# A convolution-like mixing kernel on eight cores: data transfers tied to TensorE's rounds, x loads in halves, and some stores moved to the next row stage

## The diff under test

Each store of half a chunk, each half of an x chunk (from the second tile on) and each load of factors in a row stage now first waits until TensorE has reached a given round, and no x load waits any more for the one before it to land. In a column stage the DMAs stand 0.68 rounds apart; in a row stage they are spread evenly over 32 rounds. Of the 16 chunks of a tile, 10 (in the first two tiles), 7 (in the third) or 16 (in the last) are stored in its own column stage; the remaining 6 or 9 are stored in the next tile's row stage, between the x loads. What TensorE waits for before a k0 group counts the two halves of a chunk.

```diff
@@ -47,6 +47,9 @@
 MAKES = {4: 1, 8: 2, 12: 3, 16: 4}
 EARLY_CHUNKS = 3
 WARMUPS = 28
+PACE = 0.68
+X_PARTS = 2
+AT_ONCE = (CHUNKS, 7, 10)
 POOL_FROM = (2, 5)
 Q_LAG = 3
 K_LEAD = 2
@@ -242,6 +245,13 @@
         def base_of(tile):
 
             return (tile % 2) * (PAIRS - SHARED_PAIRS)
+
+        def x_parts(tile):
+
+            return X_PARTS if tile else 1
+
+        def x_there(tile, c):
+            return x_loaded[tile % 2][c], sum(16 * x_parts(t) for t in range(tile % 2, tile + 1, 2))
 
         def region(tile, ph):
 
@@ -370,10 +380,8 @@
                 return of[first:first + CHUNK_PAIRS, :, 0, :, :, :].rearrange(
                     "a h (p s) t w -> s (h p) a (t w)", s=LANE_SETS)[lanes]
 
-            def load_x(tile, c, behind=None):
-
-                if behind is not None:
-                    sp.wait_ge(x_loaded[tile % 2][behind], tile // 2 * 16 + 16)
+            def load_x(tile, c, part=0):
+
                 if tile:
                     shift = (base_of(tile) - base_of(tile - 1)) // CHUNK_PAIRS
                     if 0 <= c + shift < CHUNKS:
@@ -383,17 +391,19 @@
                 if tile == 1 and c >= CHUNKS - EARLY_CHUNKS:
                     sp.wait_ge(built["dve"], len(items["dve"]))
                 first = base_of(tile) + c * CHUNK_PAIRS
-                sp.dma_start(outer[:, first:first + CHUNK_PAIRS, :, :].rearrange("p a t w -> p a (t w)"),
-                             strips(x, tile, c)).then_inc(x_loaded[tile % 2][c], 16)
-
-            def store(tile, c):
+                there = outer[:, first:first + CHUNK_PAIRS, :, :].rearrange("p a t w -> p a (t w)")
+                size = CHUNK_PAIRS // x_parts(tile)
+                of = slice(part * size, (part + 1) * size)
+                sp.dma_start(there[:, of], strips(x, tile, c)[:, of]).then_inc(x_loaded[tile % 2][c], 16)
+
+            def store(tile, c, halves=range(HALVES)):
                 first = base_of(tile) + c * CHUNK_PAIRS
                 for n in range(GROUPS):
                     if block_of(tile, "k1", n) // CHUNK_GROUPS == c:
                         last = n
                 sp.wait_ge(*evac_wait((tile, "k1", last)))
                 there = strips(out, tile, c)
-                for half in range(HALVES):
+                for half in halves:
                     h = HALVES - 1 - half
                     sp.dma_start(there[h * HALF:(h + 1) * HALF],
                                  outer[half * HALF:(half + 1) * HALF, first:first + CHUNK_PAIRS, :, :].rearrange(
@@ -436,25 +446,62 @@
 
             free = CHUNKS - SHARED_PAIRS // CHUNK_PAIRS
             own_items = len(items["pool"]) - STEPS * LAYERS
+            def after_round(r):
+
+                sp.wait_ge(multiplied, max(place[group] for group in rounds[min(int(r), len(rounds) - 1)]) + 1)
+
+            late = []
             for tile in range(len(TILES)):
                 coming = list(columns_order(tile + 1))
-                if tile < LAST:
+                at = round_of[tile, "q0", 0] + (K_LEAD + 1 if tile else 0)
+                own = {0: 7, 1: own_items + 3, 2: own_items + 3 + free}.get(tile, len(items["pool"]))
+                last = {0: own_items + 3, 1: own_items + 3 + free}.get(tile, len(items["pool"]))
+                if tile == LAST:
+                    for n, c in enumerate(late):
+                        for half in range(HALVES):
+                            after_round(at + (HALVES * n + half) * GROUPS / (HALVES * len(late)))
+                            store(tile - 1, c, (half,))
+                else:
+                    turns = X_PARTS * free + HALVES * len(late) + min(last - own, free)
+                    turn = GROUPS / turns
+                    for c in late[:2]:
+                        for half in range(HALVES):
+                            after_round(at)
+                            at += turn
+                            store(tile - 1, c, (half,))
                     for n in range(free):
-                        if tile == 0:
-                            load_factors(sp, "pool", 7 + n)
-                        if tile == 1:
-                            load_factors(sp, "pool", own_items + 3 + n)
-                        if tile == 2 and own_items + 3 + free + n < len(items["pool"]):
-                            load_factors(sp, "pool", own_items + 3 + free + n)
-                        load_x(tile + 1, coming[n], coming[n - 1] if n else None)
-                    if tile == 0:
-                        for i in range(7 + free, own_items + 3):
-                            load_factors(sp, "pool", i)
+                        if own + n < last:
+                            after_round(at)
+                            at += turn
+                            load_factors(sp, "pool", own + n)
+                        for part in range(X_PARTS):
+                            after_round(at)
+                            at += turn
+                            load_x(tile + 1, coming[n], part)
+                            if n + 2 < len(late):
+                                after_round(at)
+                                at += turn
+                                store(tile - 1, late[n + 2], (part,))
+                    for i in range(own + free, last):
+                        load_factors(sp, "pool", i)
                 leaving = [block_of(tile, "k1", n) // CHUNK_GROUPS for n in range(0, GROUPS, CHUNK_GROUPS)]
-                for n, c in enumerate(leaving):
-                    store(tile, c)
-                    if n >= 2 and tile < LAST and n - 2 < CHUNKS - free:
-                        load_x(tile + 1, coming[free + n - 2])
+                soon = AT_ONCE[min(LAST - tile, 2)]
+                late = leaving[soon:][::-1]
+                if tile == LAST:
+                    for c in leaving:
+                        store(tile, c)
+                else:
+                    at = round_of[tile, "k1", 0] + 3
+                    for n in range(CHUNKS):
+                        for half in range(HALVES):
+                            if 2 <= n < 2 + CHUNKS - free:
+                                after_round(at)
+                                at += PACE
+                                load_x(tile + 1, coming[free + n - 2], half)
+                            if n < soon:
+                                after_round(at)
+                                at += PACE
+                                store(tile, leaving[n], (half,))
             for c in range(CHUNKS):
                 sp.wait_ge(stored[c], len(TILES) * 32)
 
@@ -614,7 +661,7 @@
                     if before_in_bank[group]:
                         need(*evac_wait(before_in_bank[group]))
                     if ph == "k0" and block_of(*group) % CHUNK_GROUPS == (CHUNK_GROUPS - 1) * backwards(tile, ph):
-                        pe.wait_ge(x_loaded[tile % 2][block_of(*group) // CHUNK_GROUPS], tile // 2 * 16 + 16)
+                        pe.wait_ge(*x_there(tile, block_of(*group) // CHUNK_GROUPS))
                     if ph == "q1":
                         need(*evac_wait((tile, "q0", n)))
                 for j in range(UNITS):
```

## The computation

```python
def layer(x, w, qw1, qw2, kw1, kw2, qdd, kdd):     # x: [B, G, M, T, S], M = 16
    wI = w + jnp.eye(M)
    ret = jnp.einsum('BGMTS,GMN->BGNTS', x, wI)
    hq = jnp.einsum('BGMTS,BTGIM->BGITS', x, qw1)
    ret = ret + jnp.einsum('BGITS,BTGIM->BGMTS', hq, qw2)
    hk = jnp.einsum('BGMTS,BSGIM->BGITS', x, kw1)
    ret = ret + jnp.einsum('BGITS,BSGIM->BGMTS', hk, kw2)
    ret = ret + x * qdd.transpose(0, 2, 3, 1)[:, :, :, :, None]
    ret = ret + x * kdd.transpose(0, 2, 3, 1)[:, :, :, None, :]
    return ret
out = layer(layer(x, first factors), second factors)
```

## Where the time went without the edit

| | |
|---|---|
| median of 3 runs | 398.93 us (396.81 to 400.17) |
| the profiled execution's own time | 398.27 us |
| its span, slowest core | 396.5 us (cores 390.2 to 396.5) |
| TensorE busy (matmul) | 331.7 us, 84% |
| VectorE, ScalarE, GpSimd busy | 66%, 57%, 32% |
| moved by DMA | 78.65 MB, mean 198 GB/s |
| instruction queue (q8) | 67 packets, 1.10 MB |

### One profiled run, no edit

How to read it: one execution, slowest core, us unless ns; L and a number is a source line. 1 busy time by engine, 2 the same in 40 slices (tenths; PEclk the granted TensorE clock), 3 DMA queues, 4 the chain that set the end, 5 groups by cost and what they waited for, 6 DMA issues and landing times.

```text
span 396.5 us, 18709 instructions; the slowest of 8 cores (390.2 to 396.5 us)
## 1 busy us (share of the span) xinstructions
PE 331.7 (84%) x8504; PEld 314.6 (79%) x8504; DVE 259.9 (66%) x349; ACT 226.0 (57%) x466; POOL 126.0 (32%) x144
## 2 busy tenths in 40 slices
PE   8879998898777878689866888788977679999994
PEld 8879898788776867689765787788876678999994
DVE  4496388865644777675664687786546488974763
ACT  1354568866634667677564667657545455655340
POOL 0376588870000256666300006830000033430000
PEclk9999999999988999999999999999989999999998
DMA  6999966774899776555899885534799871003998
GB/s 137 302 279 301 284 176 160 169 179 105 213 293 305 198 174 166 167 170 167 216 318 309 254 214 171 180 119 124 187 284 293 233 180 45 3 5 89 253 265 246
DMA packets 77806, 78.65 MB, mean 198 GB/s; under 512 B 8096, under 2 KB 73632, under 8 KB 77728
## 3 DMA queue, kind: packets, MB, share of 16 engines
q1 hardware_dynamic: 77728, 77.46, 69.3%
HBM read 43.89 MB, written 33.55 MB: 195 GB/s over the span
## 4 chain that ended last, share of the span: by engine, by line
PE 61%; issue 13%; ACT 10%; SPq 8%; DVE 3%; DMA 3%; POOL 0%
PE prod L631 57%; ACT ring_swap L535 8%; SPq L353 4%; SPq L386 3%; PE prod L582 3%; DMA outer<-x_tiles 3%; ACT inner L548 2%; PE own_table L582 2%; DVE ring_own L488 1%; DVE outer L519 1%; POOL ring_swap L473 0%; DVE inner L519 0%; ACT outer L548 0%; SPq L403 0%; SPq L362 0%
## 5 line engine op out<-in xcount | busy, mean ns | idle before, releaser
L631 PE MATMUL prod<-inner,ring_swap 64*64 64x128 f32 x4096 | 273.9, 279 | 29.6 <-issue 15.0
L631 PE MATMUL prod<-outer,ring_own 64*64 64x128 f32 x4096 | 273.7, 280 | 25.8 <-issue 15.8
L631 PEld LDWEIGHTS prod<-outer,ring_own 64*64 64x64 f32 x4096 | 255.4, 185 | 36.8 <-issue 28.5
L631 PEld LDWEIGHTS prod<-inner,ring_swap 64*64 64x64 f32 x4096 | 256.6, 185 | 34.2 <-ACT ring_swap L535 16.5
L519 DVE TENSOR_TENSOR outer<-prod,outer 128x512 f32<-128x512 f32 x128 | 88.2, 690 | 81.3 <-PE prod L631 81.3
L548 ACT ACTIVATE inner<-prod 128x512 f32<-128x512 f32 x128 | 75.0, 605 | 91.5 <-PE prod L631 91.4
L519 DVE TENSOR_TENSOR inner<-prod,inner 128x512 f32<-128x512 f32 x128 | 85.6, 687 | 30.4 <-PE prod L631 29.4
L548 ACT ACTIVATE outer<-prod 128x512 f32<-128x512 f32 x128 | 74.9, 597 | 51.8 <-PE prod L631 51.5
L325 POOL TENSOR_TENSOR pool_factors<-pool_factors 128x512 f32<-128x512 f32 x31 | 33.3, 1075 | 92.8 <-DMA pool_factors<-q_factors 88.6
L535 ACT ACTIVATE ring_swap<-prod,same_e 128x256 f32<-128x256 f32 x128 | 50.0, 479 | 16.0 <-PE prod L582 16.0
L488 DVE TENSOR_TENSOR ring_own<-own_table,same_e 128x1024 f32<-128x1024 f32 x32 | 38.9, 1217 | 10.1 <-PE prod L631 7.7
(11 more groups left out here) (25 smaller groups left out, 34.6 us busy)
## 6 DMA issues: line engine op xcount, KB each, us to landing
outer<-x_tiles SPq DMA_DIRECT2D x64, 512.0 KB, 7.1
out_tiles<-outer SPq DMA_DIRECT2D x128, 256.0 KB, 4.2
pool_factors<-q_factors SPq DMA_DIRECT2D x28, 280.0 KB, 5.6
outer<-q_factors SPq DMA_DIRECT2D x4, 280.0 KB, 10.7
pool_factors<-k_factors SPq DMA_DIRECT2D x6, 140.0 KB, 4.9
outer<-k_factors SPq DMA_DIRECT2D x2, 140.0 KB, 4.3
base_sb<-base SPq DMA_DIRECT2D x2, 8.0 KB, 2.6
```

Source lines behind the costliest of these rows:

```text
L631: last = pe.matmul(prod[there * HALF:(there + 1) * HALF, bank(*group), j, :], ring[stream][rows, at % RINGS, :, :, one - first_matrix(tile ...
```

## Measured

New time over old: 1.039, so slower.

The changed kernel takes 413.42 us (median of 4 runs, 412.69 to 415.12) against 398.23 us for the kernel before; the ratio is 1.039, with a 95% interval from 1.033 to 1.046. It is slower by some 15 us. A fifth execution, which the median leaves out, took 411.98 us. The profiled execution took 412.69 us, the spans of its cores go from 398.0 to 410.9 us, and the slowest is core 3.

A forecast was written before the change was run, and what follows sets the result against it. It took TensorE to bound the kernel, idle mostly on late instructions. Column stages giving back about 4, 1.5 and 1.5 us, less 1 to 2 in the last row stage and about 1 in each middle one, saved some 3.5: 395.5 us (387 to 401).

The forecast's parts named there:

- a shift of bytes between stages: Change removes no byte; 3.1 MB of stores leave each of the first two column stages, 4.7 MB the third, for row stages.
- the first three column stages give back 7 us: TensorE's issue waits shrink as stores leave: about 4 us in the third column stage, about 1.5 in each of the first two.
- the third, costed at 4: Third column stage, where the third tile is stored: gives back about 4 of its 8.1 us of issue waits.
- the three later row stages pay 3 to 4 us: Row stages that take in the stores: the last pays 1 to 2 us, the middle ones about 1 each.
- The reading of the instruction waits: TensorE's "issue" idle, 30.8 us in 32 pieces, is its own instructions arriving late by DMA beside the data.
- the other side: Counter-case: middle row stages pay 2 to 3 us each in issue waits, last x halves arrive late; about 403 us.

## Looking back

### Why the prediction was wrong

The prediction was 395.5 us (387 to 401), a gain of 3.5 us; the kernel took 413.4 us.

**The main cause.** The change ties not only stores and x loads to TensorE's rounds but also the loads of factors, from which GpSimd makes tables in the same stage. In the third tile's row stage the four loads are put into rounds 6, 11, 16 and 20, and the last is issued at 257.7 us where it was issued at 246.3 before (slowest core of each profile). GpSimd's program has the work on all four loads ahead of the `ring_swap` spread of the sixth step of q1, although that spread uses none of them (they are for the seventh and eighth steps). So the spread starts at 266.1 instead of 255.0 us, and TensorE stands still for 7.1 to 8.8 us on every core. With only these four loads moved forward, the changed kernel took 400.0 us, 1.007 of the kernel before (1.002 to 1.012): that gives back about 13 of the 15 us. With only these four loads delayed, and none of the rest of the change, the kernel before took 411.3 us, 1.032 of itself undelayed (1.023 to 1.040). These 11 to 13 us are somewhat more than the delay costs in the changed kernel, as the stop was 11.0 us there against 8.0 (means of the cores).

**The step that failed.** The prediction costed the change as a shift of bytes between stages, and asked of every moved transfer how it would crowd others. It never asked of a delayed load who uses it and when, and so had the delayed loads of factors at nothing. What that takes was in the trace of the kernel before: in the third row stage GpSimd waited for the first two loads (1.60 us for the second), spent 1.07 + 0.77 + 0.66 + 0.79 us on that one and as much on each of the others, and went on from the last table to the spread at once, at 255.04 us. There was no slack behind it either: on the slowest core TensorE came to the spread almost 2 us after its end, and on two others it already waited 2.1 and 2.5 us for it. In the mean of the eight cores the change put the spread back by 10.3 us, while TensorE itself came to it 2.5 us later; the difference is 7.8 us, and the stops measure 8.0.

**The terms that the prediction had, and the stage that it had not.** These are the lengths of the stages in us, in the mean of the eight cores of one profiled execution each, from VectorE's last drain of one stage to its last of the next (a row stage ends here with q0, a column stage with k1):

| stage | before | changed | changed, four loads forward |
|---|---|---|---|
| row 1 | 35.9 | 41.0 | 41.9 |
| column 1 | 52.4 | 48.8 | 49.1 |
| row 2 | 38.5 | 40.2 | 39.8 |
| column 2 | 51.9 | 50.8 | 50.3 |
| row 3 | 37.2 | 46.4 | 36.7 |
| column 3 | 53.0 | 50.4 | 50.6 |
| row 4 | 31.1 | 32.0 | 31.8 |
| column 4 | 35.8 | 37.1 | 35.8 |

The prediction had the first three column stages give back 7 us, and with the four loads forward they gave back 7.3 (though the third, costed at 4, gave 2.4). It had the three later row stages pay 3 to 4 us, and they paid 1.5. It had no term for the first row stage, into which no store moves but where the change paces loads too, and that stage grew by 6.0 us and took back the whole gain. That the column stages came out at the forecast size is in part luck, as the reason was another: with all stores kept in the column stages, and the loads of factors of the first and third row stages earlier, the three column stages took 150.6 us together, as with the stores moved (150.6), against 157.3 before. They then moved 33.2 MB, 29.5 MB with the stores moved and 37.3 MB before, so the time did not follow the bytes. The pacing or the halves shortened them, and no run parts these two. That kernel took 401.2 us, against 399.3 us with the stores moved, ratios of 1.003 and 0.998 to the kernel before, so the moved stores neither cost nor gave anything beyond noise.

**The reading of the instruction waits was borne out.** The prediction took the idle put down to issue for TensorE's own instructions arriving late, and expected it to shrink. In the kernel before 220 of 266 such idles, 25.3 of 28.8 us a core, end 1.1 to 1.7 us after a packet of the instruction queue has landed; of TensorE's other waits only 34 of 281 do. In the changed kernel it is 197 of 237, and the eight long stops are not among them, nor are the two waits of 2.1 and 2.5 us named above. Without its long stop (8.0 us) the changed kernel's idle on issue is 24.1 us against 28.8 before; with the four loads moved forward it was 25.5 us. In the first three column stages alone it was 13.3 us before and 7.1 us with the four loads forward. Why the packets come late was not separated: the data traffic beside them remains a reading.

**The wait for x grew, as the other side said.** The other side of the prediction had the middle row stages pay 2 to 3 us each and late x loads, for 403 us in all. With the four loads forward the one middle row stage became 1.3 us longer and the other not at all. The wait for x did grow, from 2.7 to 5.6 us in the mean of the cores, and to 5.3 us with the four loads forward. The direction was right, and the size was 3 us.

**A second late table.** The same mistake stands in the first row stage, where nine loads of factors are spread over 32 rounds: GpSimd finished the `k_pieces` at 89.9 us, and TensorE waited for it 3.4 us in the mean (4.9 on the slowest core) against 0.7 us before. With the four loads forward and the transfers of that stage 0.85 rounds apart in place of 1.19 the wait was 0.1 us; the ratio went from 1.007 to 0.998, whose intervals just overlap, and the median from 400.0 to 399.3 us. The first row stage was then still 3.6 us longer than before (39.5 us), with 7.1 us of idle on issue in it against 3.3; why is open.

**The clock.** The stop costs more than its length. During it the granted clock fell from 1.00 to 0.50 (1.2 GHz), and for 4 us after the restart it stayed there: 84 matmuls in those 4 us, where the kernel before did 580 in 20 us, or 116 in 4, which makes about 1.1 us more by estimate. By the Trainium skill's page TensorE: Matmul & The Clock Gate, section What's actually happening, an idle TensorE drops to the throttled 1.2 GHz and activity releases it; the trace agrees, with 0.50 granted within the 7.4 idle microseconds. In addition, in every run of the changed kernel two neighbouring cores (2 and 3 in four runs, 0 and 1 in one) had a mean clock of 0.905 to 0.921 against 0.958 or more on the others; in the profile those two run at 0.81 from some microseconds behind the stop to the end, and take 410.7 and 410.9 us where the others take 398.0 to 404.1. Their last column stage took 41 us, and 35.8 us on the six others. The Trainium skill's page TensorE: Matmul & The Clock Gate, section Seeing it yourself, describes a peak-current limit at 13/16 of the clock (81.2%) that "takes the whole die" once three of its cores run dense matmuls; the trace has that level, but on two cores of the die's four. The kernel before shows clocks as low without any long stop: in 2 of its 25 executions beside the experiments (403.1 and 408.3 us) all four cores of one die had a mean clock of 0.80 to 0.89. What brings it on stays open: it is gone when the four loads are moved forward (no core below 0.966 in 10 runs), yet with the four loads delayed in the kernel before, where the stop is even longer, no core was below 0.958 and the kernel was about as slow; and in one run of the changed kernel the slowest core was one at 0.959. It is therefore a companion of the loss in the changed kernel, which adds to the time of the two cores, and not needed for a loss of this size.

### What to carry to other kernels

Before a load is delayed, follow it to its user, and follow that engine's program in order to whatever it does next: a load can hold up work that does not use its data at all, as the spread behind the table did here. Pace by deadline, not evenly: here the large transfers could be spread, and the small loads that feed an engine's tables in the same stage had to go first. And give every stage that a change touches a term in the sum, also one into which nothing is moved. The Trainium skill's page Perfetto Trace Analysis, section Optimization Strategy, says to take a gap on the bounding engine, find the semaphore it waits on and the instruction that will update it; on this trace that pays most where the profile says only "issue", since the 7.4 us stop ended 0.1 us after a GpSimd spread did. The length of an idle piece is one hint: in the kernel before none put down to issue was longer than 2.8 us on any core. The other is the instruction queue: most such idles ended 1.1 to 1.7 us behind one of its packets, and those that were really waits for GpSimd did not.

### What was not expected of the hardware

A stop of TensorE of 7.4 us left the granted clock at 0.50 for about 4 us of full work behind it. Two of the four cores of a die were then granted 0.81 for about 130 us while the other two were at 1.00 for nearly all of it; the runs do not say what sets this. Of TensorE's idle put down to issue in the kernel before, 25.3 of 28.8 us a core ended 1.1 to 1.7 us behind a packet of the instruction queue.
